# Where lists are sorted and read in an edge kernel: six slices of five tiles, two bodies per loop, one preparation for all lists

### What does this kernel compute?

```python
row, col = src, dst
x_i = x[row] * edge_weight[:, None]
x_j = x[col]
h = relu(concat([x_i, x_j], 1) @ W1 + b1)
messages = h @ W2 + b2
out = zeros.at[col].add(messages)
result = layernorm(x + out)          # W1 is 256 x 128, W2 is 128 x 128
```

### What does the change do?

- A list is sorted in six slices of five tiles (slots 0 to 5) instead of eight of four (slots 0 to 7).
- It is read and turned in slot 6 of its own body, with the copy to SBUF on DVE, and its stores and first loads are issued in slots 6 and 7. The transposed slots lie in a bank that the block sums use too, so slot 6's sums follow the copy.
- The loop over bodies holds two bodies, so that buffers of a list are chosen by its parity: `b_list`, `slot_meta`, `slot_w` and `list_count` are doubled, `slot_hot` and `slot_hid` get one buffer more, and the rings run on from list to list.
- The words of all lists are prepared once ahead of the stretch, stored to DRAM, and loaded list by list. Before, 20 small DVE operations did that for each list.
- Of the pack steps of a slot, DVE and ACT now do the first ahead of the sorting or spreading and the rest behind it. PE adds a pack's sums one step later. The sum of a finished list is copied by DVE, not ACT, and its end moves to slot 1.

The core of the diff:

```diff
-SLICE = 4
+SLICE = 5
...
+        def at_ring(r, q, ring):
+
+            return (q + r) % ring
+
+        def user_before(r, q, ring):
+
+            if q >= ring:
+                return q - ring
+            return max(p for p in range(PACKS) if at_ring(1 - r, p, ring) == at_ring(r, q, ring)) - PACKS
+
...
-            at = [0, 1, 3, 5, 7, 9, 11, 13, 16]
-            return range(at[i] - 2, at[i + 1] - 2)
+        def steps_in(k, i):
+
+
+
+            if isinstance(k, int) and not 0 < k <= LISTS:
+                return []
+            return ((-2, -1, 0), (1, 2), (3, 4), (5, 6), (7,), (8, 9), (10, 11), (12, 13))[i]
 
         def main_stretch(eng, body):
 
 
 
+
             for k in range(3):
-                body(k, counts=True, consumes=k > 0, finishes=k > 1)
-            with eng.Fori(3, LISTS, 1) as k:
-                body(k, counts=True, consumes=True, finishes=True)
-            body(LISTS, counts=False, consumes=True, finishes=True)
-            body(LISTS + 1, counts=False, consumes=False, finishes=True)
+                body(k, k % 2, counts=True, consumes=k > 0, finishes=k > 1)
+            with eng.Fori(3, LISTS - 1, 2) as k:
+                body(k, 1, counts=True, consumes=True, finishes=True)
+                body(k + 1, 0, counts=True, consumes=True, finishes=True)
+            body(LISTS, 1, counts=False, consumes=True, finishes=True)
+            body(LISTS + 1, 0, counts=False, consumes=False, finishes=True)
 
...
+            def store_slots(k):
+
+                sp.wait_ge(slots_copied, k + 1)
+                for a in range(2):
+                    sp.dma_start(slot_tab[bass.ds(k, 1), a, 0:KINDS * P].rearrange("l (g e) -> (l g) e", e=P),
+                                 slot_turned[0:KINDS, a, :]).then_inc(slots_stored, DMA)
+
+            def open_list(k, d, r):
+
+                base = sp.value_load(list_row[0:1, 0, bass.ds(k + (d - 1), 1)], min_val=0, max_val=NP - P)
+                hold(sp, b_gathered, of_list(k, d, PACKS, -PACKS))
+                sp.dma_start(b_list[:, r, :, :].rearrange("p k d -> p (k d)"), B_tab[bass.ds(base, P), :]
+                             ).then_inc(b_list_loaded, DMA)
+                load_pack(k, d, r, 0)
+                sp.wait_ge(slots_stored, (k + d) * (2 * DMA))
+                for q in range(4):
+                    load_row(k, d, r, q)
+                for q in range(1, 3):
+                    load_pack(k, d, r, q)
 
...
+                    if i == 6 and counts:
+                        load_list(k + 1)
+                        store_slots(k)
+                    if i == 7 and counts and not (isinstance(k, int) and k == 0):
+                        open_list(k, 1, r)
...
+                sp.wait_ge(prep_ready, PREP_STEPS)
+                sp.dma_start(list_tab, p_words[:, :, :, :].rearrange("p l a t -> p (l a t)")).then_inc(tab_stored, DMA)
...
+                prepare_lists()
+                dve.wait_ge(prep_ready, PREP_STEPS)
+                dve.wait_ge(tab_stored, 2 * DMA)
...
+            def prepare_lists():
...
+                high, low = p_high.bitcast(I32), p_low.bitcast(I32)
+                src = p_src.bitcast(I32)
+                dve.wait_ge(l_loaded, 3 * DMA)
+                then(nc.vector.tensor_scalar(high, src, 8, None, ALU.logical_shift_right))
+                then(nc.vector.tensor_scalar(low, src, 255, None, ALU.bitwise_and))
+                then(nc.vector.tensor_tensor(p_same, src, p_dst, ALU.is_equal))
+                then(nc.vector.tensor_tensor(by_list(p_self), by_list(p_dst), wide(1), ALU.subtract))
+                then(nc.vector.tensor_tensor(by_list(p_base), by_list(p_dst), wide(0), ALU.subtract))
+                then(nc.vector.tensor_copy(word(2), by_list(p_w)))
...
+                after_step(16)
+                then(nc.vector.tensor_tensor(word(WORDS), by_list(p_over), by_list(p_same), ALU.add))
+                then(nc.vector.tensor_scalar(word(0), by_list(p_self), 1.0, None, ALU.add))
+
+            def move_words(k):
+
+                dve.wait_ge(l_loaded, k * DMA + 4 * DMA)
+                nc.vector.tensor_copy(word_ps, l_words[:, 0:WORDS, :].rearrange("p w t -> p t w")).then_inc(words_moved, 1)
+                dve.wait_ge(words_moved, k + 1)
...
+            def copy_slots(k):
+
+                dve.wait_ge(slots_turned, k + 1)
+                hold(dve, slots_stored, k * (2 * DMA))
+                nc.vector.tensor_copy(slot_turned[0:KINDS, :, :], turned_ps.rearrange("g (a e) -> g a e", a=2)
+                                      ).then_inc(slots_copied, 1)
+
...
+            def sum_list(k, r):
+
+                dve.wait_ge(list_scattered, k * PACKS - PACKS)
+                hold(dve, list_turned, k - 2)
+                nc.vector.tensor_copy(list_sum[:, :], list_ps).then_inc(list_copied, 1)
+                dve.wait_ge(b_spread_ready, k * PACKS - PACKS)
+                hold(dve, list_diag_ready, k - 2)
+                dve.sem_inc(go, 1)
+                nc.vector.tensor_reduce(count_all[:, bass.ds(k + (STD - 2), 1)], list_count[:, r, :], AX.X,
+                                        ALU.add).then_inc(list_counted, 1)
+
+            def add_list(k):
+
+                at = dve.value_load(list_row[0:1, 0, bass.ds(k - 2, 1)], min_val=0, max_val=NP - P)
+                dve.wait_ge(list_turned, k - 1)
+                dve.wait_ge(sum_added, k * TILES + 1)
+                to = sumT[:, bass.ds(at, P)]
+                nc.vector.tensor_tensor(to, to, list_out_ps, ALU.add).then_inc(list_added, 1)
+                dve.wait_ge(list_added, k - 1)
+
+            def body(k, r, counts, consumes, finishes):
                 for i in range(TILES):
                     s = k * TILES + i
                     if isinstance(s, int) and s == 0:
                         one_hots(0, 0)
                         one_hots(1, 1)
-                    if consumes and i == 0:
-                        read_slots(k)
-                    if finishes and i == 0:
-                        dve.wait_ge(b_spread_ready, k * PACKS - PACKS)
-                        hold(dve, list_diag_ready, k - 2)
-                        dve.sem_inc(go, 1)
-                        nc.vector.tensor_reduce(count_all[:, bass.ds(k + (STD - 2), 1)], list_count[:, :], AX.X,
-                                                ALU.add).then_inc(list_counted, 1)
                     if counts and i == 0:
-                        prepare_list(k)
-                    if counts:
+                        move_words(k)
+                    if counts and i < SLICES:
                         find_digits(k, i)
                     if not beyond(s + 2, STD):
                         one_hots(s + 2, (i + 2) % RING)
                     pre_hidden(s, i)
+                    if finishes and i == 0:
+                        sum_list(k, r)
+                    if counts and i == 6:
+                        read_slots(k, r)
+                    todo = steps_in(k, i)
+                    for j in todo[:1]:
+                        step_list(k, 0, 1 - r, j)
                     if not (isinstance(s, int) and s == 0):
                         add_sums(s - 1)
-                    if finishes and i == 0:
-                        at = dve.value_load(list_row[0:1, 0, bass.ds(k - 2, 1)], min_val=0, max_val=NP - P)
-                        dve.wait_ge(list_turned, k - 1)
-                        dve.wait_ge(sum_added, s)
-                        hold(dve, list_added, k - 2)
-                        to = sumT[:, bass.ds(at, P)]
-                        nc.vector.tensor_tensor(to, to, b_ps[:, 0, :], ALU.add).then_inc(list_added, 1)
-                        dve.wait_ge(list_added, k - 1)
-                    if counts:
+                    if finishes and i == 1:
+                        add_list(k)
+                    if counts and i < SLICES:
                         find_places(k, i)
...
-                    if consumes:
-                        for j in pack_steps(i):
-                            if 0 <= j < PACKS:
-                                add_slots(k, j)
-                                hot_slots(k, j)
-                            if j + 2 < PACKS:
-                                spread_kinds(k, j + 2)
+                    for j in todo[1:]:
+                        step_list(k, 0, 1 - r, j)
+                    if counts and i == 6:
+                        copy_slots(k)
 
...
+            def turn_slots(k, r):
+
+                pe.wait_ge(slots_read, k + 1)
+                pe.wait_ge(sum_added, k * TILES + 6)
                 pe.sem_inc(go, 1)
                 for a in range(2):
-                    last = nc.tensor.transpose(bank[0:KINDS, 4, a * P:(a + 1) * P], slot_meta[:, a, :], ident[:, :])
+                    last = nc.tensor.transpose(turned_ps[:, a * P:(a + 1) * P], slot_meta[:, r, a, :], ident[:, :])
                 last.then_inc(slots_turned, 1)
 
...
                 pe.wait_ge(list_diag_ready, k - 1)
-                hold(pe, b_copied, k * PACKS - PACKS)
```

(167 more changed lines are left out.)

334 lines of the change are left out of this document (142 added, 192 removed).

### Where does the old version spend its time?

The page is one execution under the profiler, slowest core; times in us unless marked ns, Lnnn a source line. Parts: engine busy times, 40 slices in busy tenths (PEclk is TensorE's granted clock), DMA queues, the critical chain, the costliest instruction groups (busy, mean ns, idle before and its releaser), DMA issues.

```text
span 3443.0 us, 105807 instructions
## 1 busy us (share of the span) xinstructions
PE 2763.4 (80%) x33694; PEld 2557.2 (74%) x33694; DVE 2656.3 (77%) x8316; ACT 1976.5 (57%) x4275; POOL 2150.9 (62%) x2288
## 2 busy tenths in 40 slices
PE   6556888888888888888888888888888888888883
PEld 5445887777777887777777777877788777777782
DVE  3666887888788888888888887888888888887656
ACT  4544655555555665555555555555566555555556
POOL 3655666666666666666666666666666666666640
PEclk8756999999999999999999999999999999999975
DMA  8667877777777777877777777777777787777745
GB/s 264 205 173 211 222 219 212 212 206 218 212 214 212 215 214 220 225 217 213 209 206 217 209 213 205 217 210 216 212 219 210 222 222 216 212 211 204 223 107 149
DMA packets 941474, 722.40 MB, mean 210 GB/s; under 512 B 205674, under 2 KB 902248, under 8 KB 940961
## 3 DMA queue, kind: packets, MB, share of 16 engines
q1 hardware_dynamic: 867898, 563.59, 58.6%
q0 software_dynamic: 71680, 146.94, 15.7%
q10 hardware_dynamic: 1383, 4.95, 0.4%
HBM read 676.15 MB, written 39.00 MB: 208 GB/s over the span
## 4 chain that ended last, share of the span: by engine, by line
PE 45%; DVE 24%; issue 18%; ACT 6%; DMA 3%; DVEq 2%; SPq 1%; ACTq 0%; POOL 0%; POOLq 0%
PE bank L1665 13%; PE bank L1598 12%; DVE arrays L1157 7%; PE bank L1688 7%; DVE spare L1340 5%; PE bank L1679 3%; PE bank L1588 3%; PE bank L1634 2%; PE bank L1617 2%; ACT apart L935 2%; DVE spare L1330 2%; DVE arrays L1302 1%; DVE arrays L1294 1%; ACT spare L994 1%; PE bank L1607 1%
## 5 line engine op out<-in xcount | busy, mean ns | idle before, releaser
L825 POOL DMA_INDIRECT rows<-A_tab,src_now x2240 | 2132.7, 952 | 1123.6 <-issue 633.0
L1665 PE MATMUL bank<-spare,arrays 128*128 128x128 bf16 x9900 | 626.3, 220 | 43.7 <-DVE spare L1340 41.2
L1665 PEld LDWEIGHTS bank<-spare,arrays 128*128 128x128 bf16 x9900 | 581.5, 98 | 66.9 <-issue 64.3
L1688 PE MATMUL bank<-spare 128*128 128x128 f32 x3300 | 458.5, 283 | 213.0 <-ACT spare L994 211.0
L1598 PE MATMUL bank<-arrays 128*128 128x64 f32 x4480 | 628.0, 300 | 0.9 <-DVE sumT L1167 0.5
L1598 PEld LDWEIGHTS bank<-arrays 128*128 128x128 f32 x4480 | 599.5, 215 | 10.3 <-issue 9.8
L1157 DVE SCALAR_TENSOR_TENSOR arrays<-rows,meta_now,bank 128x128 f32<-128x128 f32 x2240 | 601.4, 342 | 3.8 <-PE bank L1588 3.8
L988 ACT COPY spare<-bank 128x512 f32<-128x512 f32 (+1 forms) x429 | 240.1, 560 | 602.6 <-PE bank L1679 587.6
L1340 DVE SCALAR_TENSOR_TENSOR spare<-bank,spare 128x128 f32<-128x128 f32 x1650 | 464.4, 343 | 154.7 <-PE bank L1665 144.4
L1688 PEld LDWEIGHTS bank<-spare 128*128 128x128 f32 x3300 | 399.7, 192 | 242.2 <-issue 234.3
L957 ACT ACTIVATE arrays<-arrays 128x1024 f32<-128x1024 f32 x280 | 295.9, 1057 | 372.7 <-DVE arrays L1157 362.1
(11 more groups left out here) (156 smaller groups left out, 3292.9 us busy)
## 6 DMA issues: line engine op xcount, KB each, us to landing
spare<-A_tab SPq DMA_DIRECT2D x396, 768.0 KB
arrays<-slot_tab SPq DMA_DIRECT2D x396, 256.0 KB
rows<-A_tab,src_now POOLq DMA_INDIRECT x2240
at_row<-at_tab SPq DMA_DIRECT2D x560, 64.0 KB
b_part<-B_tab SPq DMA_DIRECT2D x560, 48.0 KB
spare<-A_tab SPq DMA_DIRECT2D x66, 192.0 KB
B_tab<-arrays SPq DMA_DIRECT2D x24, 384.0 KB, 2.8
A_tab<-spare SPq DMA_DIRECT2D x24, 384.0 KB, 2.8
```

The source lines that it names most:

```text
L825: nc.gpsimd.indirect_dma_start(out=rows[:, slot, t, :], out_offset=None, in_=A_tab, in_offset=bass.IndirectOffsetOnAxis(ap=src_now[:, slot ...
L1665: last = nc.tensor.matmul(a_ps[:, j, :], a_spread[:, q % 2, c, j * P:(j + 1) * P], a_pack[:, q % 3, 2 * j + c, part, :], start=(c == 0 and ...
L1688: last = nc.tensor.matmul(list_ps, slot_hid[:, q % 3, j, :], slot_hot[:, q % 2, j, :], start=False, stop=False, skip_group_check=True)
```

### How fast was the old version?

| | |
|---|---|
| time, median of 3 runs | 3441.86 us (3438.69 to 3450.96) |
| profiled execution | 3444.84 us, span 3443.0 us |
| PE busy | 2763.4 us (80%), weight loads 2557.2 us (74%) |
| DVE busy | 2656.3 us (77%) |
| ACT busy | 1976.5 us (57%) |
| POOL busy | 2150.9 us (62%) |
| mean granted TensorE clock | 0.882 |
| chain that ended last | PE 45%, DVE 24%, issue 18%, ACT 6% |

### What happened to the run time?

Faster: a run takes 5.1% less time than it did.

| | before | after |
|---|---|---|
| time, median of 4 runs each | 3440.28 us (3431.69 to 3450.96) | 3263.05 us (3261.53 to 3273.25) |
| profiled execution, span | 3443.0 us | 3259.9 us |
| PE busy | 2763.4 us (80%) | 2704.0 us (83%) |
| DVE busy | 2656.3 us (77%) | 2576.9 us (79%) |
| granted clock, mean | 0.882 | 0.894 |

The ratio is 0.949, with a 95% interval of 0.9456 to 0.9523. A body is taken from the sums of its first block to those of the next body's first block (L1598 before, L1671 after).

A forecast was written before the change was run, and what follows sets the result against it. It took PE and DVE as nearly full in regular slots, with the first slot's chain leaving PE idle. 3442 - 186 + 27 = 3283 us, set at 3270 for DVE packs moved apart; range 3185 to 3365.

The forecast's parts named there:

- 5.8 us a body: Net gain forecast per eight-slot body: 7.3 us gained less 1.5 us of costs, 186 us over 32 full bodies.
- the gain priced as the first slot's excess idle time of 5.6 us and 1.7 us of slow sums: First slot of a body: PE idle of 6.8 us less a regular slot's 1.2, plus slow block sums; 7.3 us a body.
- a little more: Possible extra gain from moving the DVE packs apart; the forecast went from 3283 to 3270 us.
- the row transfers get a whole slot to land: With reading and turning in the seventh slot, a new list's rows would have one full slot to arrive.
- The stall of 3.46 us that I counted in the first slot: DVE standing inside the first slot's chain for nothing the profile shows, within that slot's 6.8 us of PE idle.
- Preparation once for all, 27 us ahead of the stretch: Preparing all lists ahead of the long stretch: 19 DVE operations, 23 us, plus about 4 us for the store, mostly exposed.
- 1.5 us a body for unequal slots and the wait in the seventh: Deduction for larger load products, about 0.3 us in six slots, and seventh-slot sums waiting about 1 us for a DVE copy.
- The way to slower: Five-tile slots at DVE's pace, seventh-slot wait restoring the slow clock: body stays 92.5 us, total 3480 us; slower had chance 0.08.
- The gathers were no floor: Gathers in each slot, 8 x (0.95 + 0.30 us of issue), take 10 us a slot and don't yet limit the kernel.

### Why the prediction came out near the time, and not by its reasons

The forecast was 3270 us and 3263.05 were measured. That they are close is luck: 5.8 us a body were priced and 5.9 came, but the largest term stood at the wrong place.

- **Main cause.** The kernel became faster because DVE and ACT now do the first pack step of a slot ahead of the sorting and spreading instead of doing all of them behind. With that alone put back in the slots 1 to 7 (slots are counted from 0), the changed kernel took 3562.17 us, some 300 us more; with that order (and the sums of a pack on PE one step later, with the buffers for it) as the only edit to the kernel before, it took 3221.56 us, 0.9335 of the 3447.72 beside it. The later sums alone make no measurable difference in the changed kernel: without them it took 3272.65 us, at the same ratio of 0.949. The bank of gathered rows ties the engines: PE gathers a pack in 1.50 us, DVE adds it in 1.12 us, then PE may gather again. In the kernel before, the two additions of a regular slot fell 2.8 us apart, and PE stood 1.2 to 1.7 us in each; in the changed kernel they fall some 5.2 us apart, and PE's idle time from the sums of slot 2 to those of slot 4 is below 0.2 us a slot. The Trainium skill, in "Perfetto Trace Analysis", section Optimization Strategy, says to look for the gaps on the engine one wants to fill and to ask which dependency could start sooner. The trace agrees: PE's idle time in six regular slots fell from 8.05 to 4.08 us a body.

- **The step that failed: the gain priced as the first slot's excess idle time of 5.6 us and 1.7 us of slow sums.** I took the 1.2 us by which PE and DVE wait for each other in a regular slot as given, and priced only what the first slot had beyond it. It was the other way round. Of the 5.9 us that a body lost, 4.0 are PE idle in the regular slots; the two stretches around a body's start gave 0.4 us (6.80 to 6.36), and the block sums there still took 3.65 us against 1.95 in regular slots. I named the moved steps in half a sentence, as "a little more", though the order of two engines' work was in the diff and the 1.2 us of a regular slot in the rows.

- **The step under it: "the row transfers get a whole slot to land".** They got less. The seventh slot's sums now wait for the copy, so the eighth slot's follow only 5.1 us later, and the rows were issued 3.5 us behind those (1688.39 after 1684.91). DVE was ready for them 3.4 us after the issue and stood 4.2 us more. With the rows issued a slot earlier (rows of an older list), the kernel took 3145.96 us, so the moved chain still costs about 117 us. It was moved, not shortened.

- **The stall of 3.46 us that I counted in the first slot.** It belongs to the turn of the loop: two bodies per loop alone gave 29.5 us (3418.24 against 3447.72), 2.0 us for each of 15 turns saved. The Trainium skill, in "Advanced Engine Details and Errata", section Control Flow Timing, gives about 108 ns for a compare and branch. The stall measured here, 3.1 to 3.4 us on DVE in the mean, is far longer, so the branch alone doesn't make it. The traces point to the fetching of instructions. DMA queues of the kernel after in the 3.0 us of one stall (packets, MB, share of 16 engines):

```profile
q8 instruction: 1, 0.02, 2.5%
q14 instruction: 2, 0.02, 2.1%
```

From 700 to 3000 us the 3.4 us ahead of DVE's first instruction hold three such packets, of 8 and 16 KB, at each of the 13 starts behind a turn, and none at the 14 others; in the kernel before, one or two at each of its 25 starts. The Trainium skill, in "Advanced Engine Details and Errata", section ISA Cache, says that the instruction cache has only two lines. For which engine these packets come, and whether they are what takes the time, no run here shows.

- **Preparation once for all, 27 us ahead of the stretch: right in kind, a little large.** The 19 operations over 1,020 columns ran from 143.33 to 160.78 us, 17.5 us and not 23, since eight of them took 0.7 to 0.8 us and eleven 1.2. With the store, the first block's sums began 22.5 us later (186.7 against 164.2).

- **1.5 us a body for unequal slots and the wait in the seventh: not isolated.** The two costs named for it, 0.3 us in six slots and 1 us in the seventh, come to 2.8 us, not 1.5. The load product grew as priced, from 1.19 to 1.45 us, but six of them take 8.7 us a list where eight took 9.0. In the stretches from slot 2 to slot 4 DVE is now full (0.03 us idle), so five tiles fill those slots, but no run separates what that costs. Everything else in the change together, from reading in the seventh slot to two bodies per loop, is worth less than nothing: the order alone took 0.9335 of the kernel before, all of it together 0.949.

- **The way to slower** (five-tile slots of about 12.4 us at DVE's pace) did not come, but it was close to what the order prevented: with the steps behind the sorting again the slots 2 and 3 took 12.1 us and a body 95.4 us.

The gathers were no floor, as forecast: 64 of them, at 0.95 us and 0.30 us of issue, make 80 us, and a body took 86.0. With the rows early it took 82.2, so little is left above them.

### What carries over to other kernels?

When two engines hand one buffer back and forth several times in a loop body, spread the hand-overs over the body, with other work of both engines between them; look at the distance of the same instruction's starts in the timeline before adding buffers. A wait of about a microsecond in every slot can be worth more than a stall of seven microseconds that comes once in eight slots (here 8.05 against 6.80 us of PE idle time a body), and it is easily taken for granted. Moving a chain to an earlier slot helps only by the time that the slots behind it last, so find the transfer at its end and ask when that is issued.

### What did the runs show of the hardware?

- The turn of a long loop is not free: DVE stood 3.4 us in the mean among its first instructions after a turn (84.9 us in 25 before, 44.6 in 13 after), with nothing in the profile to wait for, once per turn, and 3.1 us (36.9 in 12) in the kernel before with two bodies per loop. Instruction packets of 8 and 16 KB arrived within the 3.4 us ahead of each start behind a turn, and at none of the starts without one.
- The time of the same sums tells the clock: 3.65 us in the first slot at granted clocks of 0.73 and 0.79 in the windows around, 1.95 us in a regular slot at 1.00; so part of the work runs at 1.2 GHz and part at 2.4. The Trainium skill, in "TensorE: Matmul & The Clock Gate", Part 1, says that the slow clock is the default and that activity releases it. The trace agrees: the clock fell where PE had idled 5.3 us of 12.4, and with the rows early it stayed at 0.96 there with 2.7 us idle of 8.1. In the next stretch it then was 0.81 in the mean of 28 bodies against 0.77, and the sums took 3.2 us against 3.65, so most of the slow work stayed.
